# Layer 0 of a two-layer block: statistics of both normalisations from accumulating outputs, and a subtraction folded into the sum for dt

## The diff under test

Both normalisations lose their `bn_stats` and `bn_aggr` on DVE. The sum of the input comes from two ACT copies with an accumulating output, the sum of x1 from the DVE operation that makes x1, now one for each 128-token tile. ACT then makes the negative mean, scaled, and two squares with an accumulating output that give the variance. POOL waits for the sum before its first operation and for the variance before its second. In `dt`, the pass that sets small logarithms to zero is gone; the value that ACT's logarithm gives for one, taken once at set-up, is subtracted within the sum.

```diff
             def rsqrt(b, j, sums, var, ve, rs, mr):
+                wait(pool, sum_ready[j], b, 1)
+                before(pool, xn_ready[j], b, 1)
+                pool.tensor_tensor(mr[:], sums[:], minus_mean[:].broadcast_to([P, TT]), ALU.mult
+                                   ).then_inc(mn_ready[j].sem, 1)
                 wait(pool, var_ready[j], b, 1)
-                before(pool, xn_ready[j], b, 1)
-                pool.tensor_tensor(mr[:], mv[:, :, 0], minus_one[:].broadcast_to([P, TT]), ALU.mult
-                                   ).then_inc(mn_ready[j].sem, 1)
-                pool.tensor_tensor(ve[:], mv[:, :, 1], eps[:], ALU.add).then_inc(ve_ready[j].sem, 1)
+                pool.tensor_tensor(ve[:], var[:], eps[:], ALU.add).then_inc(ve_ready[j].sem, 1)
...
         def _(act):
+            act.activation(ln_one[:], minus_one[:], ACT.Ln, scale=-1.0).then_inc(set_up.sem, 1)
...
+            def spread(b, j, src, out, sums, off, var):
+                wait(act, sum_ready[j], b, 1)
+                act.mul(off[:], sums[:], -1.0 / D ** 1.5).then_inc(off_ready[j].sem, 1)
+                wait(act, off_ready[j], b, 1)
+                for t in range(TT):
+                    ins = act.activation(out[:, t], src[:, t], ACT.Square, bias=off[:, t:t + 1], scale=D ** -0.5,
+                                         accum_out=var[:, t:t + 1])
+                ins.then_inc(var_ready[j].sem, 1)
...
+                if step == "stats1":
+                    wait(act, xa_in, b, 16)
+                    before(act, zc_ready, b, 1)
+                    for t in range(TT):
+                        ins = act.activation(e2[:, t], xa[:, t], ACT.Copy, accum_out=sum1[:, t:t + 1])
+                    ins.then_inc(sum_ready[0].sem, 1)
+                    spread(b, 0, xa, e2, sum1, off1, var1)
...
+                elif step == "x1":
+                    spread(b, 1, x1, xr, sum2, off2, var2)
...
         def _(dve):
-            def stats(b, j, src, bn, mv):
-                for t in range(TT):
-                    dve.bn_stats(bn[:, t], src[:, t]).then_inc(bn_done[j].sem, 1)
-                wait(dve, bn_done[j], b, TT)
-                dve.tensor_copy(scrap[:], mhalf[:, 0:1])
-                for t in range(TT):
-                    ins = dve.bn_aggr(mv[:, t], bn[:, t])
-                ins.then_inc(var_ready[j].sem, 1)
...
-                if step == "stats1":
-                    wait(dve, xa_in, b, 16)
-                    stats(b, 0, xa, bn1, mv1)
...
                 elif step == "dt":
                     wait(dve, l_ready, b, 1)
-                    dve.scalar_tensor_tensor(ln, ln, 1e-9, ln, ALU.is_gt, ALU.mult).then_inc(lz_ready.sem, 1)
-                    wait(dve, lz_ready, b, 1)
                     wait(dve, zc_ready, b, 1)
                     before(dve, dA_ready, b, CH)
-                    dve.tensor_tensor(dt[:], ln, zr[:], ALU.add).then_inc(dt_ready.sem, 1)
+                    dve.scalar_tensor_tensor(dt[:], ln, ln_one[:, 0:1], zr[:], ALU.subtract, ALU.add
+                                             ).then_inc(dt_ready.sem, 1)
...
-                    dve.tensor_tensor(x1[:], xr[:], tp[:], ALU.add).then_inc(x1_ready.sem, 1)
-                    wait(dve, x1_ready, b, 1)
-                    stats(b, 1, x1, bn2, mv2)
+                    for t in range(TT):
+                        ins = dve.scalar_tensor_tensor(x1[:, t], xr[:, t], 1.0, tp[:, t], ALU.mult, ALU.add,
+                                                       accum_out=sum2[:, t:t + 1])
+                    ins.then_inc(x1_ready.sem, 1)
```

More of the change, by code:

```diff
@@ L291, in layer0 @@
         minus_one = sb("minus_one", [P, 1])
-        scrap = sb("scrap", [P, 1])
+        minus_mean = sb("minus_mean", [P, 1])
+        ln_one = sb("ln_one", [P, 1])
         xa = sb("xa", [P, TT, D])
@@ L296, in layer0 @@
         colA = sb("colA", [P, 24])
-        bn1, bn2 = sb("bn1", [P, TT, 6]), sb("bn2", [P, TT, 6])
-        mv1, mv2 = sb("mv1", [P, TT, 2]), sb("mv2", [P, TT, 2])
+        sum1, sum2 = sb("sum1", [P, TT]), sb("sum2", [P, TT])
+        off1, off2 = sb("off1", [P, TT]), sb("off2", [P, TT])
+        var1, var2 = sb("var1", [P, TT]), sb("var2", [P, TT])
         ve1, ve2 = sb("ve1", [P, TT]), sb("ve2", [P, TT])
@@ L304, in layer0 @@
         e = sb("e", [P, KT, T])
+        e2 = e[:].rearrange("p (a c) t -> p a (c t)", a=TT)
         zr = sb("zr", [P, KT, T])
@@ L341, in layer0 @@
         xr_in, colB_in, rowG_in, x2_out = S("xr_in", 16), S("colB_in", 16), S("rowG_in", 16), S("x2_out", 16, ahead=16)
-        bn_done, var_ready = [S(f"bn_done{j}", TT) for j in (1, 2)], [S(f"var_ready{j}", 1) for j in (1, 2)]
+        x1_ready = S("x1_ready", 1)
+        sum_ready, off_ready = [S("sum_ready1", 1), x1_ready], [S(f"off_ready{j}", 1) for j in (1, 2)]
+        var_ready = [S(f"var_ready{j}", 1) for j in (1, 2)]
         ve_ready, rs_ready = [S(f"ve_ready{j}", 1) for j in (1, 2)], [S(f"rs_ready{j}", 1) for j in (1, 2)]
@@ L350, in layer0 @@
         e_ready, u_ready = S("e_ready", 1), S("u_ready", 1)
-        l_ready, lz_ready = S("l_ready", 1), S("lz_ready", 1)
+        l_ready = S("l_ready", 1)
         c_ready, zc_ready = S("c_ready", 1), S("zc_ready", 1)
@@ L360, in layer0 @@
         yt_ready, yT_ps = S("yt_ready", 1), S("yT_ps", 1)
-        x1_ready = S("x1_ready", 1)
         h2f_ready, h2_ready = S("h2f_ready", 1), S("h2_ready", 1)
@@ L481, in _, with rsqrt @@
             pool.memset(minus_one[:], -1.0).then_inc(set_up.sem, 1)
+            pool.memset(minus_mean[:], -1.0 / D).then_inc(set_up.sem, 1)
             pool.memset(dA[:, :, :, 0:1], 0.0).then_inc(set_up.sem, 1)
-            pool.wait_ge(set_up.sem, 4)
-            def rsqrt(b, j, mv, ve, rs, mr):
+            pool.wait_ge(set_up.sem, 5)
+            def rsqrt(b, j, sums, var, ve, rs, mr):
+                wait(pool, sum_ready[j], b, 1)
+                before(pool, xn_ready[j], b, 1)
+                pool.tensor_tensor(mr[:], sums[:], minus_mean[:].broadcast_to([P, TT]), ALU.mult
+                                   ).then_inc(mn_ready[j].sem, 1)
                 wait(pool, var_ready[j], b, 1)
-                before(pool, xn_ready[j], b, 1)
-                pool.tensor_tensor(mr[:], mv[:, :, 0], minus_one[:].broadcast_to([P, TT]), ALU.mult
-                                   ).then_inc(mn_ready[j].sem, 1)
-                pool.tensor_tensor(ve[:], mv[:, :, 1], eps[:], ALU.add).then_inc(ve_ready[j].sem, 1)
+                pool.tensor_tensor(ve[:], var[:], eps[:], ALU.add).then_inc(ve_ready[j].sem, 1)
                 wait(pool, ve_ready[j], b, 1)
@@ L498, in part @@
                 if step == "stats1":
-                    rsqrt(b, 0, mv1, ve1, rs1, mr1)
+                    rsqrt(b, 0, sum1, var1, ve1, rs1, mr1)
                 elif step == "x1":
-                    rsqrt(b, 1, mv2, ve2, rs2, mr2)
+                    rsqrt(b, 1, sum2, var2, ve2, rs2, mr2)
                 elif step == "h2":
@@ L510, in _ @@
             act.wait_ge(const_in.sem, 80)
-            act.wait_ge(set_up.sem, 4)
+            act.wait_ge(set_up.sem, 5)
+            act.activation(ln_one[:], minus_one[:], ACT.Ln, scale=-1.0).then_inc(set_up.sem, 1)
             act.activation(A[:], A[:], ACT.Exp).then_inc(a_ready.sem, 1)
@@ L535, in part @@
             def part(step, b, i):
-                if step == "norm1":
+                if step == "stats1":
[5 more added lines that the diff above has]
+                    spread(b, 0, xa, e2, sum1, off1, var1)
+                elif step == "norm1":
                     normalise(b, 0, xa, xa, rs1, mr1)
+                elif step == "x1":
+                    spread(b, 1, x1, xr, sum2, off2, var2)
                 elif step == "norm2":
@@ L610, in _ @@
             dve.wait_ge(const_in.sem, 80)
-            dve.wait_ge(set_up.sem, 4)
+            dve.wait_ge(set_up.sem, 6)
             a0, a1 = vecs[:, 2 * KT:2 * KT + MI], vecs[:, 2 * KT + MI:2 * KT + 2 * MI]
             dve.tensor_scalar(a0, a0, 0.5, None, ALU.mult).then_inc(set_up.sem, 1)
-            dve.wait_ge(set_up.sem, 5)
+            dve.wait_ge(set_up.sem, 7)
             dve.tensor_tensor(a1, a1, a0, ALU.mult).then_inc(set_up.sem, 1)
-            dve.wait_ge(set_up.sem, 6)
-            def stats(b, j, src, bn, mv):
-                for t in range(TT):
-                    dve.bn_stats(bn[:, t], src[:, t]).then_inc(bn_done[j].sem, 1)
-                wait(dve, bn_done[j], b, TT)
-                dve.tensor_copy(scrap[:], mhalf[:, 0:1])
-                for t in range(TT):
-                    ins = dve.bn_aggr(mv[:, t], bn[:, t])
-                ins.then_inc(var_ready[j].sem, 1)
+            dve.wait_ge(set_up.sem, 8)
             def times_b(b, c):
@@ L640, in part @@
             def part(step, b, i):
-                if step == "stats1":
-                    wait(dve, xa_in, b, 16)
-                    stats(b, 0, xa, bn1, mv1)
-                elif step == "log":
+                if step == "log":
```

## What the kernel has to compute

```python
def _layernorm(x, axis=-1, eps=1e-05):
    m = jnp.mean(x, axis=axis, keepdims=True)
    v = jnp.var(x, axis=axis, keepdims=True)
    return (x - m) / jnp.sqrt(v + eps)

# state-space part, 16 states for each of 512 features
dt = softplus(dt_in @ dt_proj_w.T + dt_proj_b)
dA, dBx = exp(dt[..., None] * A), dt[..., None] * B[:, :, None, :] * x[..., None]
h = dA_t * h + dBx_t                     # scan over 256 tokens
y = einsum('bdn,bn->bd', h, C_t) + D * x

# layer 0
h = _layernorm(x) * (1 + ca) + sa
x = x + ga * state_space(h)
h = _layernorm(x) * (1 + cb) + sb
x = x + gb * feed_forward(h)             # silu(gate) * up, 1376 inner features
```

## The kernel as it stood

| what | value |
|---|---|
| median of 3 runs | 1708.79 us (1708.37 to 1710.09) |
| the profiled execution's own time | 1716.29 us |
| its span | 1714.5 us, 23835 instructions |
| busy over the span | PE 80%, DVE 67%, ACT 39%, POOL 21% |
| busy from 340 to 410 us (70 us, layer 0) | PE 57.94, DVE 68.28, ACT 35.75, POOL 15.83 us; granted PE clock 0.93 |
| busy from 740 to 800 us (60 us, last scanned sample) | PE 43.09, DVE 51.86, ACT 25.19, POOL 10.27 us; granted PE clock 0.86 |

### Its profile

How to read it: one execution, slowest core, us unless ns; L and a number is a source line. 1 busy time by engine, 2 the same in 40 slices (tenths; PEclk the granted TensorE clock), 3 DMA queues, 4 the chain that set the end, 5 groups by cost and what they waited for, 6 DMA issues and landing times. The chain is left out here.

```text
span 1714.5 us, 23835 instructions
## 1 busy us (share of the span) xinstructions
PE 1370.4 (80%) x9154; PEld 1023.5 (60%) x9154; DVE 1156.5 (67%) x1100; ACT 669.7 (39%) x1321; POOL 361.1 (21%) x351
## 2 busy tenths in 40 slices
PE   5627588887989797978892268999999999998896
PEld 1115476676767575756671245677777777676665
DVE  4559999999999999998734425646464646453432
ACT  2256354555555464634321304242424242424141
POOL 0002120404040402111002111323232323232112
PEclk9758799899989899999995668999999999999797
DMA  9431111111121121210004644343434352525110
GB/s 377 143 124 50 62 69 62 63 73 38 50 92 50 61 81 61 81 49 32 1 19 151 145 64 119 70 114 73 109 70 113 66 114 65 117 51 119 26 40 19
DMA packets 62025, 140.77 MB, mean 82 GB/s; under 512 B 14417, under 2 KB 32337, under 8 KB 53777
## 3 DMA queue, kind: packets, MB, share of 16 engines
q1 hardware_dynamic: 61968, 140.00, 28.5%
HBM read 113.76 MB, written 25.69 MB: 81 GB/s over the span
## 5 line engine op out<-in xcount | busy, mean ns | idle before, releaser
L670 DVE TENSOR_TENSOR_SCAN l_w<-l_dA,l_w 128x2048 f32<-128x2048 f32 x64 | 282.5, 4414 | 1.3 <-ACT l_dA L524 0.4
L727 PE MATMUL ys<-l_w,l_ident 128*128 128x256 f32 x1024 | 251.4, 402 | 38.0 <-DVE l_w L676 38.0
L727 PEld LDWEIGHTS ys<-l_w,l_ident 128*128 128x128 f32 x1024 | 206.1, 203 | 89.1 <-DVE l_w L676 43.2
L524 ACT ACTIVATE l_dA<-l_dt,l_A 128x255 f32<-128x255 f32 x512 | 210.5, 500 | 46.5 <-DVE l_dt L657 44.8
L743 PE MATMUL gu<-l_h2h,w 128*128 128x256 f32 (+1 forms) x704 | 190.2, 308 | 13.5 <-POOL l_h2l L504 6.9
L743 PE MATMUL gu<-l_h2l,w 128*128 128x256 f32 (+1 forms) x704 | 174.0, 285 | 0.0
L753 PE MATMUL op<-w,l_hh 128*128 128x512 f32 (+1 forms) x352 | 170.6, 614 | 0.0
L1304 DVE TENSOR_REDUCE l_nm<-l_bank 128x6 f32<-128x768 f32 x128 | 118.1, 952 | 75.2 <-PE l_bank L1399 74.8
L488 POOL TENSOR_TENSOR l_mr<-l_mv,l_minus_one 128x2 f32<-128x2 f32 x16 | 34.9, 2182 | 623.3 <-DVE l_mv L625 622.5
L743 PEld LDWEIGHTS gu<-l_h2h,w 128*128 128x128 f32 (+1 forms) x704 | 134.0, 190 | 27.1 <-issue 10.4
L676 DVE TENSOR_TENSOR l_w<-l_w,l_Cb 128x2048 f32<-128x2048 f32 x64 | 148.2, 2315 | 0.0
(11 more groups left out here) (190 smaller groups left out, 2705.9 us busy)
## 6 DMA issues: line engine op xcount, KB each, us to landing
l_Bb<-s_bc SPq DMA_DIRECT2D x16, 1024.0 KB, 4.6
l_Cb<-s_bc SPq DMA_DIRECT2D x16, 1024.0 KB, 6.8
wm<-in_wmod SPq DMA_DIRECT2D x6, 2048.0 KB, 13.5
l_Qs<-s_qk SPq DMA_DIRECT2D x96, 128.0 KB, 5.0
l_Ks<-s_qk SPq DMA_DIRECT2D x96, 128.0 KB, 7.0
raw<-in_w SPq DMA_DIRECT2D x8, 1024.0 KB, 13.0
s_qk<-l_rph SPq DMA_DIRECT2D x32, 256.0 KB, 2.2
s_qk<-l_rpl SPq DMA_DIRECT2D x32, 256.0 KB, 2.5
```

The source lines that it names most:

```text
L524: ins = act.activation(dA[:, s, n, 1:T], dt[:, k, 1:T], ACT.Exp, scale=A[:, k, h * NH + n:h * NH + n + 1])
L670: dve.tensor_tensor_scan(ws, dA[:, i % DR].rearrange("p n t -> p (n t)"), ws, 0.0, ALU.mult, ALU.add).then_inc(scanned.sem, 1)
L727: ins = pe.matmul(ys[:, k], ident[:], w[:, s, n], start=False, stop=(h == HALF - 1 and k % 2 == 1 and n == NH - 1), skip_group_check=True)
```

## Expected

DVE was taken to bound layer 0's loop. Five turns +11.5 us, the turn before +3, last scanned sample -1.5, passes -3.7, statistics -1.5, first and last sample +2.5, with 1 us for accumulator reads: about +10, 1720 us, range 1700 to 1729.

## On the chip

Run time went up by 0.55%.

The changed kernel takes 1719.14 us (median of 16 runs, 1715.09 to 1730.15), the kernel before 1709.88 us over its 16 runs beside them. The ratio is 1.0055, 95% interval 1.004 to 1.007, so the change costs 7 to 12 us. The profiled execution took 1720.63 us, its span is 1718.8 us.

The account below looks back on a forecast made before the run.

Parts of the forecast that it names:

- DVE bounds layer 0's loop: Layer 0's loop, where the change acts: DVE sets the time, busy almost without a gap in a full turn.
- 4.2 us of DVE work saved a turn: Each turn: the 1.22 us logarithm pass and 3.06 us of statistics leave DVE, about 0.1 us comes back.
- The 0.1 us for splitting x1: DVE's x1 sum, split in two: gives back about 0.1 us of work a turn, an estimate.
- Every turn would look as the last scanned sample of the kernel before did: Scan straight after x1: POOL's first norm2 operation held 4.22 us, norm2 late, DVE idle 3.04 us for the tanh.
- The discount for the lower PE clock in that sample: Scan of chunk 1 to chunk 3: 29.6 against 22.4 us, 7.2 lost, counted as 6.5 for the lower PE clock.
- 2.3 us more for a full turn: Each of five full turns: +6.5 us of delay less 4.2 us of DVE work, together +11.5 us.
- The turn before the five full ones, +3 us for waits behind norm2: Turn before the five full ones, where decays wait behind norm2: about +3 us, an estimate.
- Ahead of the first x1 two passes over the logarithm less, -2.4 us, and one input's statistics less, -1.5: Outside the turns: three logarithm passes less were counted at -3.7 us in all, one more input's statistics at -1.5.
- The last scanned sample only gains, -1.5 us: Last scanned sample of layer 0: it had the bubble already, so it only gains, -1.5 us.
- ACT's longer statistics lying open in the first and last sample, +2.5 us: First and last sample: ACT's longer statistics lie open there, +2.5 us.
- 1 us for accumulator reads on ACT: ACT: accumulator reads add 1 us, included in the total of about +10 us.
- Two rivals: Follow-up experiments' rivals: ACT's late x1 variance, 1700 to 1710 us; tanh behind norm2 in ACT's order, 1700 to 1704.

## Afterwards

### Why the prediction was right, and which of its terms missed

The main cause of the 0.55% loss: the statistics that left DVE had stood between x1, the residual sum, and the next scan. While DVE made the next input's, 1.5 of the 3.06 us that both sets took, POOL could run its four small operations for norm2, the normalisation of x1. Without them the scan follows x1 at once, POOL's first small operation takes 4.16 instead of 0.20 us, its second 2.29 instead of 0.20, and norm2 starts 7.7 us after the scan (302.24 against 294.51) instead of 0.2 us (301.08 against 300.92). DVE then waits for what comes behind norm2 on ACT and PE, 7.93 us in the first full turn where it waited 0.70 us before. The proof is the changed kernel with one wait more, in which DVE idles 3.29 us a turn until POOL is through and only then scans: it took 1697.8 us instead of 1719.1.

The Trainium skill (SBUF — State Buffer, section Who interferes with whom) says that a DVE instruction with two SBUF inputs contends with a GpSimd instruction that reads SBUF, and one with at most one SBUF input outside the two-port modes doesn't. The trace agrees: beside the scan and the products, with two SBUF inputs, POOL's two-element operations took 2.2 to 4.3 us, and one in each full turn of the kernel before 8.7 us; beside `bn_stats` with one SBUF input they took 0.2, and the power took 0.69 beside the inner tile's operations, each with an input in PSUM.

Step by step:

- DVE bounds layer 0's loop: right. DVE was busy 97.3 of 100 us, and taking the pass over the logarithm away alone made the kernel 10 us faster (1701.0 us), about all that its eight executions are worth.
- 4.2 us of DVE work saved a turn: right, 3.09 us between x1 and the scan and 1.20 us in the sum for dt, 4.29 in all. The 0.1 us for splitting x1 didn't appear: two operations and their accumulator reads take 1.21 us, the single one took 1.24.
- Every turn would look as the last scanned sample of the kernel before did, which has no next input and so no second statistics: right, to the same 3.04 us wait for the tanh.
- The discount for the lower PE clock in that sample, 6.5 us lost from the scan of chunk 1 to that of chunk 3 instead of 7.2: wrong. The five turns lost 7.68, 7.33, 7.19, 7.09 and 7.04 us there, 7.27 in the mean, which is the loss without a discount. The granted PE clock in that stretch was 0.77 in the last scanned sample before and 0.77 to 0.78 in the changed turns (0.86 to 0.90 in the full turns before), so the changed turns ran at that sample's clock too, and the discount for it fell away.
- 2.3 us more for a full turn, where 2.46 was measured: this near by luck in part. By the loss and the saving the turn would have grown by 3.0 us; 0.5 us came back later in it, which the prediction didn't have. The trace names 0.4 us of that: in two of the five turns before, DVE had waited 1.1 us for PE and no longer does.
- The turn before the five full ones, +3 us for waits behind norm2, less 1.2 for the one pass over the logarithm that lies in it: mis-sized, it grew by 0.6 us. DVE there waits 5.6 us for the decays, as thought, and 8.1 us in all, but that turn had a wait of 2.2 us before, which the prediction left out. By waits and work alone +1.6 us would be due. The last 1.0 us is a hold the other way round: in the kernel before, DVE's product with C started beside a 128x1024 operation of POOL and took 4.43 us instead of 2.28; in the changed kernel the product with B did and took 3.32 instead of 2.27. That is 1.1 us less.
- Ahead of the first x1 two passes over the logarithm less, -2.4 us, and one input's statistics less, -1.5: right, the first x1 came 3.9 us earlier.
- The last scanned sample only gains, -1.5 us: right in its sign, 2.0 us from its x1 to the last sample's x1.
- ACT's longer statistics lying open in the first and last sample, +2.5 us: mis-sized. Nothing of it shows at the start, and from the last sample's x1 to layer 0's last store the changed kernel takes 0.4 us more.
- 1 us for accumulator reads on ACT: nothing shows it. ACT is through with them 2.84 us before POOL lets norm2 start.

So the mechanism held, and the misses partly cancel: the five turns cost 0.8 us more than forecast, what lies outside them and the accumulator reads 4.8 us less. Layer 0 lost 7.4 us in the profiled executions, one of each kernel, where these terms make about 11; that lies inside the interval of the whole, 7 to 12 us. That 1720 us came within 1 us of the measured 1719.1 is therefore closer than its terms deserve, and in part luck.

Two rivals fell. With x1's statistics back on DVE the kernel took 1731.7 us and DVE's wait stayed 3.04 us, while ACT idled 10.45 us for POOL, so a late variance from ACT isn't it. In the last scanned sample of the kernel before, the same 3.04 us stood with no statistics on ACT at all. With ACT's tanh put ahead of norm2 the kernel took 1730.3 us, so ACT's order isn't it either: the 3.04 us wait went, POOL's last operation was held 2.19 us beside the product with C, and DVE waited 4.82 us for the decays, ACT's exponentials for the next scan.

### What to carry to other kernels

Work on the bounding engine can be what lets another engine run: before taking it off, look at what ran beside it, and on whose path that lies. If a run of the same kernel already holds a stretch without that work, as the last turn of a loop often does, read the new waits and their price from there. And where a tiny operation of POOL stands on the path and DVE goes on to long operations on two SBUF tensors, a deliberate wait of DVE can be cheaper than the race: 3.29 us of idling bought back 7.93 us of waits, less the 1.60 that stayed. Set against that what the offload then brings: with the deliberate wait the kernel took 0.9922 of the time before (interval 0.9896 to 0.9948), and the subtraction folded into the sum for dt alone, with all statistics left on DVE, 0.9941 (0.9924 to 0.9957). The intervals overlap, so moving the statistics off DVE shows no clear gain even then: the 3.06 us a turn that it takes off DVE are idled away again.

### What the runs showed of the hardware that was not expected

A held POOL operation doesn't always get in when DVE passes from one operation to the next. In the changed kernel it did at the end of the scan (4.16 us). In the kernel before, the last of POOL's four operations for norm1, the normalisation of the next input, stayed held for 8.71 us, across the product with C, a scan and the product with B, and ended only when DVE came to an operation on PSUM. Timeline of the kernel before, DVE and then POOL:

```profile
308.27 2.28 DVE L676 TENSOR_TENSOR l_w<-l_w,l_Cb 128x2048 f32<-128x2048 f32 x1
310.47 4.41 DVE L670 TENSOR_TENSOR_SCAN l_w<-l_dA,l_w 128x2048 f32<-128x2048 f32 x1
314.80 2.26 DVE L637 TENSOR_TENSOR l_w<-l_dtx,l_Bb 128x2048 f32<-128x2048 f32 x1
316.99 1.22 DVE L697 TENSOR_TENSOR op<-op,l_rowG 128x1024 f32<-128x1024 f32 x1
```
```profile
307.63 0.69 POOL L492 TENSOR_TENSOR l_rs<-l_ve,l_mhalf 128x2 f32<-128x2 f32 x1
308.41 8.71 POOL L495 TENSOR_TENSOR l_mr<-l_mr,l_rs 128x2 f32<-128x2 f32 x1
```

The Trainium skill (SBUF — State Buffer, section Who interferes with whom) says that the loser fully blocks while the winner holds the ports for its whole instruction; here the wait lasted through three instructions. In the kernel where DVE waits for POOL before the scan it was 8.98 us, over the same three. What decides at such a boundary stays open.

DVE is held as well, where POOL was first. In the turn before the five full ones a product of DVE, which otherwise takes 2.3 us, stretched beside POOL's 128x1024 operation. Timeline of the kernel before, POOL and then DVE, where it took 4.43 us:

```profile
220.77 4.44 POOL L504 TENSOR_TENSOR l_h2l<-l_xr,l_h2h 128x1024 fp32r<-128x1024 f32 x1
```
```profile
222.93 4.43 DVE L676 TENSOR_TENSOR l_w<-l_w,l_Cb 128x2048 f32<-128x2048 f32 x1
```

And of the changed kernel, where it took 3.32 us:

```profile
218.73 2.93 POOL L510 TENSOR_TENSOR l_h2l<-l_xr,l_h2h 128x1024 fp32r<-128x1024 f32 x1 [7.09 <-ACT l_h2h L618]
```
```profile
220.49 3.32 DVE L653 TENSOR_TENSOR l_w<-l_dtx,l_Bb 128x2048 f32<-128x2048 f32 x1 [0.99 <-PE ys L739]
```

In the changed kernel the delay of norm2 has one good side: norm1's operations fall into DVE's idle time, and that one takes 0.20 us.
